# Turned queries and softmax weights: PSUM emptied in one full copy each, halves placed by DMA; later weight loads issued by ScalarE

## The diff under test

- The turned queries leave PSUM in one ScalarE copy of 128 partitions into a new tile `qc` (written with a stride of 16 elements) in place of two of 64 partitions. Two DMAs from SyncE's queue take the halves of `qc` to the zero-padded `qT`, whose layout becomes position by group, so that each partition's part is contiguous; the scores read it with a stride of 16 elements.
- The turned softmax weights leave PSUM in one ScalarE copy of 128 partitions into `pc`; VectorE's copy is gone. Two DMAs take the halves of `pc` to `pt`.
- The scores and the values wait for these DMAs. The turn of the keys, which reuses the bank of the weights, waits for the one copy alone.
- The loads of the later layers' weights move from SyncE's queue to the end of ScalarE's slots. The stores of the output move behind SyncE's loop.
- `sg` and `gated` lie in `q4`, which makes room.

```diff
-    qT = sb("qT", [P, 2, 4, 4, 2, WIN])
+    qc, qT = sb("qc", [P, S]), sb("qT", [P, 2, 2 * WIN, 16])
-    pt = sb("pt", [P, 4, 2, 2, 2, WIN])
+    pc, pt = sb("pc", [P, S]), sb("pt", [P, 2, 4, 2, 2, WIN])
-    sg, gated = sb("sg", [P, 2, P]), sb("gated", [P, 2, P])
+    sg, gated = (q4[:, m, 0:2 * P].rearrange("p (b n) -> p b n", b=2) for m in range(2))
...
     def heads_apart(u, e):
-        return qT[e * DH:(e + 1) * DH, u % 2].rearrange("p a w e i -> p (a w) e i")[:, :, e]
+        return qT[e * DH:(e + 1) * DH, u % 2, e * WIN:(e + 1) * WIN].rearrange("p i g -> p (i g)")
     def keys_apart(a):
-        return pt[a * DH:(a + 1) * DH].rearrange("p g w e a i -> p (g w e) a i")[:, :, a]
+        return pt[a * DH:(a + 1) * DH, a].rearrange("p g w e i -> p (g w e i)")
...
-                        ps[strip:strip + DH, SC, col:col + DH], qT[:, u % 2, hp, w],
+                        ps[strip:strip + DH, SC, col:col + DH], qT[:, u % 2, :, 4 * hp + w],
-                            v[:, h * DH:(h + 1) * DH], pt[:, hp, wlo, e],
+                            v[:, h * DH:(h + 1) * DH], pt[:, :, hp, wlo, e],
...
-                pe.wait_ge(ts["turned_queries_copied"], u - 2 + 1)
+                pe.wait_ge(ts["queries_spread"], 32 * (u - 2 + 1))
-                pe.wait_ge(ts["lower_weights_copied"], u - 3 + 1)
-                pe.wait_ge(ts["upper_weights_copied"], u - 3 + 1)
+                pe.wait_ge(ts["weights_spread"], 32 * (u - 3 + 1))
-                after(pe, "lower_weights_copied", u - 3 + 1)
-                after(pe, "upper_weights_copied", u - 3 + 1)
+                after(pe, "weights_copied", u - 3 + 1)
...
             act.wait_ge(ts["weights_turned"], u - 3 + 1)
-            after(act, "heads_ready", u - 3)
-            nc.scalar.copy(keys_apart(0), ps[0:DH, T0, :].rearrange("p (g i) -> p g i", i=WIN)).then_inc(
-                ts["lower_weights_copied"], 1)
+            after(act, "weights_spread", 32 * (u - 3))
+            nc.scalar.copy(pc[:], ps[:, T0, :]).then_inc(ts["weights_copied"], 1)
...
-            after(act, "scores_ready", u - 3 + 1)
-            for e in range(2):
-                last = nc.scalar.copy(heads_apart(u - 1, e), ps[e * DH:(e + 1) * DH, T1, :]
-                                      .rearrange("p (g i) -> p g i", i=WIN))
-            last.then_inc(ts["turned_queries_copied"], 1)
+            after(act, "queries_spread", 32 * (u - 1))
+            nc.scalar.copy(qc[:].rearrange("p (i g) -> p g i", g=16), ps[:, T1, :].rearrange(
+                "p (g i) -> p g i", i=WIN)).then_inc(ts["turned_queries_copied"], 1)
...
+    def later_weights(act, u):
+        l, i = divmod(u, UNITS_PER_LAYER)
+        b = TB * l
+        if i == 0 and l + 1 < DEPTH:
+            act.wait_ge(ts["weights_left"], 6 * (l + 1))
+            act.dma_start(raw[:], t["Wqkv"][l + 1]).then_inc(ts["projections_in"], 16)
+        if l > 0 and i == 4:
+            act.wait_ge(ts["attention_projected"], b)
+            act.dma_start(wo[:], t["Wo"][l]).then_inc(ts["wo_in"], 16)
+        if l > 0 and i == 5:
+            act.wait_ge(ts["up_projected"], b)
+            act.dma_start(w1[:], t["W1"][l]).then_inc(ts["w1_in"], 16)
+        if l > 0 and i == 6:
+            act.wait_ge(ts["down_projected"], b)
+            act.dma_start(w2[:], t["W2"][l]).then_inc(ts["w2_in"], 16)
...
-    def weights_copied_on_vector(dve, u):
-        if has(u - 3):
-            dve.wait_ge(ts["weights_turned"], u - 3 + 1)
-            after(dve, "heads_ready", u - 3)
-            nc.vector.tensor_copy(keys_apart(1),
-                                  ps[DH:, T0, :].rearrange("p (g i) -> p g i", i=WIN)).then_inc(
-                                      ts["upper_weights_copied"], 1)
...
         for slot in range(SLOTS):
-                (SyncE's loads of raw, wo, w1, w2 for the later layers)
+            if has(u - 3):
+                sp.wait_ge(ts["weights_copied"], u - 3 + 1)
+                after(sp, "heads_ready", u - 3)
+                for a in range(2):
+                    sp.dma_start(keys_apart(a), pc[a * DH:(a + 1) * DH, :]).then_inc(ts["weights_spread"], 16)
+            if has(u - 1):
+                sp.wait_ge(ts["turned_queries_copied"], u - 1 + 1)
+                after(sp, "scores_ready", u - 3 + 1)
+                for e in range(2):
+                    sp.dma_start(heads_apart(u - 1, e), qc[e * DH:(e + 1) * DH, :]).then_inc(ts["queries_spread"], 16)
+        for j in range(TB):
+            sp.wait_ge(ts["output_ready"], j + 1)
+            sp.dma_start(out[j * P:(j + 1) * P, :], xraw[:, j, :]).then_inc(ts["output_stored"], 16)
```

More of the change, by code:

```diff
@@ L159, in local_semaphores @@
              "queries_squared values_copied squares_summed squares_bounded norms_log inverse_norms rotary_added "
-             "normed queries_turned keys_turned turned_queries_copied turned_keys_copied scores_ready maxima_ready "
+             "normed queries_turned keys_turned turned_queries_copied queries_spread turned_keys_copied scores_ready maxima_ready "
              "maxima_subtracted exponentials weights_summed inverse_sums weights_ready weights_turned "
-             "lower_weights_copied upper_weights_copied heads_ready heads_copied stream_zero stream_lower "
+             "weights_copied weights_spread heads_ready heads_copied stream_zero stream_lower "
              "stream_upper tokens_rounded tokens_left eps_set masks_ready weights_rounded weights_left "
@@ L646, in weights_copied @@
             act.wait_ge(ts["weights_turned"], u - 3 + 1)
-            after(act, "heads_ready", u - 3)
-            if u == 3:
-                act.wait_ge(ts["zeros_set"], 4)
-                act.wait_ge(cs["zeros_stored"], 16 * 2)
-            nc.scalar.copy(keys_apart(0), ps[0:DH, T0, :].rearrange("p (g i) -> p g i", i=WIN)).then_inc(
-                ts["lower_weights_copied"], 1)
+            after(act, "weights_spread", 32 * (u - 3))
+            nc.scalar.copy(pc[:], ps[:, T0, :]).then_inc(ts["weights_copied"], 1)
     def biases_copied(act, slot):
@@ L709, in turned_copies @@
             act.wait_ge(ts["queries_turned"], u - 1 + 1)
-            after(act, "scores_ready", u - 3 + 1)
-            if u == 1:
-                act.wait_ge(ts["zeros_set"], 4)
-            for e in range(2):
-                last = nc.scalar.copy(heads_apart(u - 1, e), ps[e * DH:(e + 1) * DH, T1, :]
-                                      .rearrange("p (g i) -> p g i", i=WIN))
-            last.then_inc(ts["turned_queries_copied"], 1)
+            after(act, "queries_spread", 32 * (u - 1))
+            nc.scalar.copy(qc[:].rearrange("p (i g) -> p g i", g=16), ps[:, T1, :].rearrange(
+                "p (g i) -> p g i", i=WIN)).then_inc(ts["turned_queries_copied"], 1)
         if has(u - 1):
@@ L846, in scalar @@
                 chunk_queries(act, 0)
+            later_weights(act, slot)
         b = NT - 3
@@ L964, in gated_up @@
             last.then_inc(ts["hidden_ready"], 1)
-    def weights_copied_on_vector(dve, u):
-        if has(u - 3):
-            dve.wait_ge(ts["weights_turned"], u - 3 + 1)
-            after(dve, "heads_ready", u - 3)
-            if u == 3:
-                dve.wait_ge(ts["zeros_set"], 4)
-                dve.wait_ge(cs["zeros_stored"], 16 * 2)
-            nc.vector.tensor_copy(keys_apart(1),
-                                  ps[DH:, T0, :].rearrange("p (g i) -> p g i", i=WIN)).then_inc(
-                                      ts["upper_weights_copied"], 1)
     def maxima(dve, u):
@@ L1075, in vector @@
             fed_forward(dve, down)
-            weights_copied_on_vector(dve, u)
             if has(u):
@@ L1139, in vector @@
         b = NT - 3
-        weights_copied_on_vector(dve, NU)
         maxima(dve, NU)
@@ L1147, in vector @@
         differences(dve, NU + 1)
-        weights_copied_on_vector(dve, NU + 1)
         sums(dve, NU + 1)
@@ L1152, in vector @@
         centred(dve, b + 1)
-        weights_copied_on_vector(dve, NU + 2)
         gated_up(dve, b)
@@ L1266, in sync @@
         sp.wait_ge(ts["zeros_set"], 4)
-        zeros = pt[:].rearrange("p g w e a i -> p (g w e a i)")
+        zeros = pt[:].rearrange("p a g w e i -> p (a g w e i)")
         sp.dma_start(vpad[0:CCH], zeros[0:CCH, 0:D]).then_inc(cs["zeros_stored"], 16)
@@ L1285, in sync @@
                 l, tb, hf = unit(u)
[L1286 to L1299, removed]
                 c = slice(hf * S, hf * S + S)
@@ L1311, in sync @@
                         ts["values_shifted"], 16)
[L1312 to L1316, removed]
+            if has(u - 3):
+                sp.wait_ge(ts["weights_copied"], u - 3 + 1)
+                after(sp, "heads_ready", u - 3)
+                if u == 3:
+                    sp.wait_ge(ts["zeros_set"], 4)
+                    sp.wait_ge(cs["zeros_stored"], 16 * 2)
+                for a in range(2):
[8 more added lines that the diff above has]
+            sp.dma_start(out[j * P:(j + 1) * P, :], xraw[:, j, :]).then_inc(ts["output_stored"], 16)
```

## The program it belongs to

```python
def local_attention(q, k, v):            # per batch and head, windows w = 32
    bq, bk, bv = windows of q, k, v
    bk2, bv2 = own window and the one before it
    sim = einsum('bhwie,bhwje->bhwij', bq, bk2) * 8.0
    attn = softmax(where(mask, -max, sim), -1)
    return einsum('bhwij,bhwje->bhwie', attn, bv2)

def attn_layer(x, Wqkv, qs, ksc, Wo):    # 16 heads of 64
    q, k, v = split(x @ Wqkv, 3)
    q, k = l2norm(q) * qs, l2norm(k) * ksc
    q, k = rotary with scale(q), rotary with 1/scale(k)
    return local_attention(q, k, v) @ Wo

def ffn_layer(x, g, bln, W1, b1, W2, b2):
    a, gate = split(layernorm(x) * g + bln @ W1 + b1, 2)
    return a * gelu(gate) @ W2 + b2

for i in range(6):
    x = attn_layer(shift_tokens(x), ...) + x
    x = ffn_layer(shift_tokens(x), ...) + x
```

## Where the time went without the edit

| | us |
|---|---|
| median of 3 timed executions | 502.97 (502.63 to 503.46) |
| span of the profiled execution, slowest core (core 2) | 499.9 |
| spans of all 8 cores in it | 497.5 to 499.9 |

### Its profile

How to read it: one execution, slowest core, us unless ns; L and a number is a source line. 1 busy time by engine, 2 the same in 40 slices (tenths; PEclk the granted TensorE clock), 3 DMA queues, 4 the chain that set the end, 5 groups by cost and what they waited for, 6 DMA issues and landing times.

```text
span 499.9 us, 15228 instructions; the slowest of 8 cores (497.5 to 499.9 us)
## 1 busy us (share of the span) xinstructions
PE 442.6 (89%) x5826; PEld 366.8 (73%) x5826; DVE 437.7 (88%) x776; ACT 392.3 (78%) x834; POOL 328.6 (66%) x310
## 2 busy tenths in 40 slices
PE   0677899999999998989999899989999999899884
PEld 0455678878878877877778778778777778778763
DVE  2878899999999998998999888999999889999667
ACT  2579698798898788977977988867988967778683
POOL 3677769649669649767667696675696775475300
PEclk9899999999999999999999999999999999999996
DMA  7653100402300502200412110411210001211000
GB/s 199 217 187 91 29 17 23 167 22 67 86 18 19 170 22 66 86 19 17 152 42 64 52 54 18 149 33 45 81 46 27 22 23 45 85 46 33 3 3 21
DMA packets 15119, 32.06 MB, mean 64 GB/s; under 512 B 2172, under 2 KB 5832, under 8 KB 14408
## 3 DMA queue, kind: packets, MB, share of 16 engines
q1 hardware_dynamic: 15048, 31.09, 20.4%
HBM read 18.72 MB, written 0.56 MB: 39 GB/s over the span
## 4 chain that ended last, share of the span: by engine, by line
DVE 30%; PE 25%; issue 21%; ACT 19%; DMA 3%; SPq 1%; POOL 0%; DVEq 0%; ACTq 0%; POOLq 0%
DVE ssq L1079 8%; DVE pt L973 4%; ACT qT L714 4%; ACT sq L761 4%; PE ps L568 4%; PE ps L301 3%; DVE pr L991 3%; PE ps L289 3%; DVE fm L930 3%; DVE rprod L1055 3%; ACT kT L720 3%; PE ps L312 3%; DMA raw<-in_Wqkv 3%; PE ps L326 2%; PE ps L291 2%
## 5 line engine op out<-in xcount | busy, mean ns | idle before, releaser
L1055 DVE TENSOR_TENSOR rprod<-ps,tab 128x1024 f32<-128x1024 f32 x96 | 117.2, 1222 | 24.8 <-ACT sq L761 15.9
L1228 POOL TENSOR_TENSOR pr<-pr,rinv 128x512 f32<-128x512 f32 x48 | 50.2, 1045 | 116.5 <-DVE rinv L1005 116.5
L1198 POOL TENSOR_TENSOR qs<-rprod 128x512 f32<-128x512 f32 x96 | 121.3, 1285 | 1.7 <-DVE rprod L1055 1.7
L1214 POOL TENSOR_TENSOR qs<-qs,rr 128x512 f32<-128x512 f32 x96 | 99.8, 1050 | 20.5 <-ACT rr L704 20.5
L289 PE MATMUL ps<-wh,xl 128*128 128x512 f32 x144 | 63.5, 441 | 17.7 <-DVE cob L1130 4.6
L301 PE MATMUL ps<-con,qs 128*128 128x128 f32 x384 | 62.0, 285 | 0.8 <-ACT qT L714 0.8
L1079 DVE TENSOR_REDUCE ssq<-sq 128x16 f32<-128x1024 f32 x48 | 58.5, 1220 | 1.4
L312 PEld LDWEIGHTS ps<-kT,qT 128*64 128x64 f32 x1536 | 48.7, 138 | 13.6 <-issue 13.6
L291 PE MATMUL ps<-wh,xh 128*128 128x512 f32 x144 | 57.7, 401 | 0.0
L290 PE MATMUL ps<-wl,xh 128*128 128x512 f32 x144 | 57.6, 400 | 0.0
L714 ACT COPY qT<-ps 64x512 f32<-64x512 f32 x96 | 55.2, 575 | 1.1 <-PE ps L301 0.5
(11 more groups left out here) (133 smaller groups left out, 1007.0 us busy)
## 6 DMA issues: line engine op xcount, KB each, us to landing
vsh<-vnat SPq DMA_DIRECT2D x48, 192.0 KB, 2.4
raw<-in_Wqkv SPq DMA_DIRECT2D x5, 1536.0 KB, 7.2
wo<-in_Wo SPq DMA_DIRECT2D x6, 512.0 KB, 3.6
vsh<-vnat SPq DMA_DIRECT2D x36, 64.0 KB, 2.2
w<-in_W SPq DMA_DIRECT2D x6, 341.0 KB, 3.2
w<-in_W SPq DMA_DIRECT2D x6, 192.0 KB, 3.3
raw<-in_Wqkv SPq DMA_DIRECT2D x3, 256.0 KB, 5.8
raw<-in_Wqkv SPq DMA_DIRECT2D x1, 768.0 KB, 13.0
```

What stands on the lines that cost most here:

```text
L1055: return nc.vector.tensor_tensor(prod[:, :, j, :].rearrange("p c (h d) -> p c h d", d=DH), ps[:, bank, :].rearrange("p (h d) -> p h d", d= ...
L1198: nc.gpsimd.tensor_tensor(qs[:, u % 2, j].rearrange("p (h s d) -> p h s d", s=2, d=HALF), prod[:, 0, j].rearrange("p (h s d) -> p h s d", ...
L1214: nc.gpsimd.tensor_tensor(q3, q3, rr[:, 8 * j:8 * j + 8].unsqueeze(2).broadcast_to([P, 8, DH]), ALU.mult).then_inc(ts["normed"], 1)
```

## Measured

The edit cost 28.3% of the run time.

| | us |
|---|---|
| before, median of 4 | 502.8 (501.8 to 503.5) |
| after, median of 4 | 645.4 (643.5 to 646.0) |
| ratio | 1.283, 95% interval 1.280 to 1.286 |
| span of the profiled execution after, slowest core (core 1) | 644.0 |

A forecast was written before the change was run, and what follows sets the result against it. TensorE was taken to set the pace, busy 36.7 of 40 us a slot pair. Net stalls of 28 us at most, taken as 18, plus perhaps 3 us for fill, drain, issues and caught spreads gave 524 us, range 503 to 546.

The forecast's parts named there:

- the way of one DMA pair: Behind each copy out of PSUM: issue 0.51 us, landing 2.2 us, so the second half arrives 2.8 us after the copy.
- how often TensorE waits: Before values and scores: stalls of 1.8 us a pair of slots, net 1.2, over 23 pairs 28 us at most, taken as 18.
- my term: Stalls per pair: before the values 0.7 us plus 0.3 in odd slots; before the scores 1.5 us, about 0.7 of it hidden.
- the large load: Spreads caught behind weight loads, counted together with fill, drain and ScalarE's issues: perhaps 3 us in all.
- the stride of 64 bytes: Query copy and score loads: removing one of ScalarE's two query copies saves 0.58 us a slot; no cost given for the step.
- the relief: VectorE's weights copy (0.69 us a slot) and one ScalarE query copy (0.58 us) go; credited 0.6 us a pair of slots.

## Afterwards

### Why the prediction was wrong

**The direction was right, the size far off.** I had forecast 524 us (503 to 546) and 645.4 came: 142.6 us lost where I had counted 21.

**Main cause.** The halves of queries and weights reach their tiles by DMA, about 3 us after the copy out of PSUM, and TensorE, which sets the pace, comes to them before that. In the changed kernel the waits before the values (51.7 us) and before the scores (48.9 us) sum to 100.6 us; before, the same two places had 7.5 us. With both detours and the moved loads kept and the stride of the queries taken out (their elements then in a wrong order, all sizes kept), the kernel took 612.2 us, 109 us more than before. The query DMAs alone cost 55 us (557.8 against 502.9), the weights' DMAs with the moved loads 64 us (566.5 against 502.9). With the weights alone copied as before, the changed kernel still took 640.6 us: the waits before the values were gone, and those before the scores rose from 48.9 to 90.0 us.

**The whole sum.** On the slowest core the profiled span grew by 144.1 us: 93.1 us of waits at the two places, 43.8 us of longer score matmuls and 27.8 us of other matmuls at a lower clock, less 20.6 us by which TensorE's other waits shrank. Of this sum I had priced only the first term and a relief.

**Step that held: the way of one DMA pair.** I had put it at 2.8 us behind the copy (an issue of 0.51 us, a landing of 2.2 us). Measured were 2.95 us for the queries alone, and 3.2 to 3.25 us in the changed kernel, where the weights' pair also stands behind the two DMAs that shift the values on the same queue. The Trainium skill, page "DMA: Bandwidth & Descriptors", section "Anatomy of one DMA — SWDGE (gpsimd) path", gives for a DMA issued by GpSimd a fixed cost of about 2.0 us whatever the size, and the bytes at 436 GB/s on top: as an estimate 2.15 us for 64 KB and 2.30 us for 128 KB. SyncE's DMAs here landed in 2.2 us (64 KB) and 2.3 us (128 KB), close to it.

**Step that failed: how often TensorE waits.** I had counted stalls of 1.8 us for a pair of slots, 1.0 before the values and 0.8 before the scores, read off one pair of slots of the kernel before, and had cut the sum of 28 us to 18. Before the values TensorE waited in 40 of 48 slots, 1.3 us each, which is 2.15 us a pair: twice my term. Before the scores, leaving out the four longest waits, it was 22.1 us, 0.9 us a pair, near my term. With the query DMAs alone TensorE waited before the scores in 36 of 48 slots, 56.9 us in all; with the weights' DMAs alone before the values in all 48, 66.1 us. So the slack that I had read in one pair isn't there in most slots. Why it is so small there, no run isolates.

**Step that failed: the large load.** I had given 3 us to fill, drain, issues and spreads caught behind weight loads together. Four query spreads (pairs of DMAs that take the halves to their tile) met the 1.5 MB load of the next layer's projection weights; TensorE waited 5.4 to 8.7 us for each, 26.8 us in all. With these loads cut to 64 columns the kernel took 614.6 us, some 31 us less, and its longest wait before the scores was 2.4 us. Issued from SyncE's queue instead, the load met the weights' spreads, with four waits of 6.6 to 8.6 us, and the time stayed (642.0 us). The Trainium skill, page "DMA: Bandwidth & Descriptors", section "Issuing engines are not separate DMA queues", says that DMAs run on the same 16 DMA engines whichever engine starts them; the long waits, which came with the load on either queue, agree. Smaller loads met the query DMAs as well: beside one of 512 KB and one of 341 KB the scores began 4.9 and 5.2 us after the first query DMA was issued, where 2.9 us is usual.

**Step that was missing: the stride of 64 bytes.** The new layout lets each DMA write one contiguous run a partition, but ScalarE writes and TensorE loads the queries at a step of 16 elements. I priced the copy at the 0.58 us of a plain one and the loads not at all. The load went from 138 to 207 ns and the score matmuls from 55.3 to 99.1 us in sum; the copy went to 1.04 us, so that of the 1.16 us of the two old copies only 0.12 came back, not 0.58. With the layout alone the kernel before took 568.7 us, 66 us more. In the changed kernel, where waits take up part of it, removing the stride gave 33 us. The Trainium skill, page "SBUF — State Buffer", section "Door 1: The DMA port swizzle", says that accesses to the same line of 16 bytes run at full bandwidth and that each access that crosses to a new line pays a penalty. The longer loads and writes at a step of 64 bytes agree with it; other steps were not tried.

**Step that failed: the relief.** VectorE lost its 0.69 us a slot and was busy 32.0 us less. I had credited 0.6 us a pair. VectorE and ScalarE are idler (63% and 60% busy, from 88% and 78%), as both now wait for TensorE: ScalarE's copies of the weights alone waited 101.1 us for the turns before them. What the relief is worth stays open: no run takes VectorE's copy away without the DMAs.

**The moved loads** cost some us by themselves (510.3 us against 502.3, single executions up to 515.6): at the end of ScalarE's slot one of the feed-forward loads is issued too late for the down projection, which waits 7.2 us in all where it waited 1.0. The stores behind SyncE's loop and the new place of `sg` and `gated` were not run alone.

**The clock** adds what the prediction left out. Its mean fell from 0.989 to 0.895 on the slowest core, and 27.8 us of TensorE's additional busy time are matmuls other than the scores, the same in number and shape as before. It follows the waits: late in the 8.7 us wait, and in the first 3 us of work after it, the granted clock was at 0.50 of full, the 1.2 GHz level, and a mask matmul took 0.59 us in place of 0.38. In the run with the small loads the mean was 0.924 on the slowest core.

### What to carry to other kernels

A copy that an engine makes in 0.6 us isn't cheap to replace by a DMA when its reader is the engine that sets the pace: price the whole way (copy, place in the queue, issue, landing), compare it with the reader's earliest arrival in every kind of slot, and ask what large transfer can be in flight then. Price a changed layout at every engine that reads or writes it, as a step that is good for the DMA can be bad for the other two. When two late inputs feed one in-order engine, taking one back alone may show little (5 us here for the weights' DMAs, which alone, with the moved loads, had cost 64); put each alone into the kernel before, too. Read the slack from many slots, not from one pair.

### What the runs showed of the hardware

- A load of 64 stationary fp32 columns took 206 to 207 ns at a step of 64 bytes and 138 ns at a step of 4 bytes. A chain of 32 such loads with their matmuls followed it (1.92 against 1.01 us).
- ScalarE's copy from PSUM took 1.04 us with a write step of 64 bytes and 0.58 us without, the same for 64 as for 128 partitions.
- A transfer of 128 KB inside SBUF that lands in 2.3 us took up to 9.4 us to land beside a load of 1.5 MB that another queue had issued 1 us before.
